# ScalarE computes the rounded normalised channels from the residual itself

**Profile.** One profiled execution on the slowest core, in us unless ns is written; L12 is line 12 of the kernel. 1 busy time (PEld: TensorE's weight loads), 2 busy tenths in 40 slices (PEclk: granted clock), 3 DMA queues, 4 the chain that ended last, 5 costly groups with the idle time before them and its releaser, 6 DMA issues.

```text
span 2897.5 us, 48870 instructions
## 1 busy us (share of the span) xinstructions
PE 2753.6 (95%) x15460; PEld 2275.5 (79%) x15460; DVE 2017.0 (70%) x3128; ACT 1814.6 (63%) x3147; POOL 1463.5 (51%) x825
## 2 busy tenths in 40 slices
PE   6899999999999999999999999999999999999978
PEld 4678877788787878878787787887878778787867
DVE  3786776767667586775867767677676866758653
ACT  3775765756667575665756657566675756657553
POOL 2654545545455454554545445454554545545442
PEclk9999999999999999999999999999999999999999
DMA  3220212102121021211202122021210212112000
GB/s 94 55 59 13 64 41 71 41 16 56 41 71 41 24 53 36 71 41 37 59 25 63 41 56 56 15 56 41 71 41 16 56 41 71 41 33 58 14 30 15
DMA packets 45931, 131.80 MB, mean 45 GB/s; under 512 B 8752, under 2 KB 10800, under 8 KB 45616
## 3 DMA queue, kind: packets, MB, share of 16 engines
q1 hardware_dynamic: 45616, 127.96, 17.0%
HBM read 35.66 MB, written 16.78 MB: 18 GB/s over the span
## 4 chain that ended last, share of the span: by engine, by line
issue 45%; POOL 37%; PE 12%; DVE 2%; DMA 2%; ACT 1%; SPq 1%; POOLq 1%; DVEq 0%; ACTq 0%
POOL probs L1012 32%; PE ring L474 7%; POOL chan_lo L1032 3%; PE acc L474 2%; POOL og_lo L1032 2%; PE tbank L622 2%; PE acc L656 1%; PE acc L654 1%; DMA q_st<-o_f 1%; DVE pt_lo L851 1%; DMA k_ll<-k_ll 1%; POOLq L1011 0%; DVE negmax L954 0%; POOL rstd L1021 0%; SPq L389 0%
## 5 line engine op out<-in xcount | busy, mean ns | idle before, releaser
L1012 POOL TENSOR_TENSOR probs<-probs,rden 128x1024 f32<-128x1024 f32 x640 | 1214.5, 1905 | 1221.5 <-DVE rden L960 1221.5
L693 ACT ACTIVATE pt_hi<-tbank 128x512 fp32r<-128x512 f32 x1280 | 701.1, 597 | 592.5 <-PE tbank L622 562.4
L851 DVE TENSOR_TENSOR pt_lo<-tbank,pt_hi 128x512 fp32r<-128x512 f32 x1280 | 821.1, 682 | 260.1 <-ACT pt_hi L693 256.3
L954 DVE TENSOR_REDUCE negmax<-ring 128x1 f32<-128x1024 f32 x640 | 778.9, 1217 | 145.9 <-PE ring L474 143.3
L701 ACT ACTIVATE probs<-ring,negmax 128x1024 f32<-128x1024 f32 x640 | 717.8, 1122 | 149.1 <-DVE negmax L954 144.7
L622 PEld LDWEIGHTS tbank<-ident_word,probs_word 128*128 128x128 f32 x5120 | 505.0, 140 | 192.6 <-DVE pt_lo L851 111.2
L622 PE MATMUL tbank<-ident_word,probs_word 128*128 128x128 f32 x5120 | 542.7, 245 | 65.7 <-DVE pt_lo L851 49.0
L474 PE MATMUL ring<-k_hh,q_st 128*128 128x512 f32 x1024 | 433.0, 423 | 14.5 <-DMA q_st<-o_f 4.2
L474 PE MATMUL ring<-k_ll,q_st 128*128 128x512 f32 x1024 | 403.5, 394 | 0.0
L656 PE MATMUL acc<-pt_lo,v_st 128*128 128x512 f32 x1024 | 401.4, 392 | 0.0
L654 PE MATMUL acc<-pt_hi,v_st 128*128 128x512 f32 x1024 | 400.5, 391 | 0.0
(11 more groups left out here) (105 smaller groups left out, 3553.7 us busy)
## 6 DMA issues: line engine op xcount, KB each, us to landing
k_hh<-k_hh SPq DMA_DIRECT2D x96, 256.0 KB, 2.9
k_ll<-k_ll SPq DMA_DIRECT2D x96, 256.0 KB, 4.3
resid<-in_x_dram SPq DMA_DIRECT2D x32, 512.0 KB, 4.4
out_dram<-resid SPq DMA_DIRECT2D x64, 256.0 KB, 2.2
x_stage<-in_x_dram SPq DMA_DIRECT2D x31, 512.0 KB, 3.3
q_st<-q_st SPq DMA_DIRECT2D x32, 256.0 KB, 3.6
q_st<-o_f SPq DMA_DIRECT2D x32, 256.0 KB, 3.9
q_st<-x_stage SPq DMA_DIRECT2D x32, 256.0 KB, 3.3
```

Of the source, the lines that this page charges most:

```text
L693: return nc.scalar.activation(dst, src, ACT.Identity, **kw)
L851: return nc.vector.tensor_tensor(dst, src, hi.bitcast(F32), ALU.subtract)
L954: nc.vector.tensor_reduce(negmax[:, b:b + 1], ring[at.ring_buffer(tile)][:, :], axis=AX.X, op=ALU.max, negate=True).then_inc(max_done, 1)
L1012: pool.tensor_tensor(probs[:, b, :], probs[:, b, :], rden[:, b:b + 1].to_broadcast([P, HW]), ALU.mult).then_inc(norm_done, 1)
```

**Timings so far.**

- time, median of 3 runs: 2907.91 us (2907.39 to 2912.09)
- profiled execution: its own time: 2899.28 us
- profiled execution: span: 2897.5 us
- granted TensorE clock, mean: 0.988
- TensorE matmul busy: 2753.6 us (95%)
- VectorE busy: 2017.0 us (70%)
- ScalarE busy: 1814.6 us (63%)
- GpSimd busy: 1463.5 us (51%)

**Task.**

```python
def group_norm(x, w, b):
    xg = x.reshape(B, GROUPS, C // GROUPS, H, W)
    mu = xg.mean(axis=(2, 3, 4), keepdims=True)
    var = xg.var(axis=(2, 3, 4), keepdims=True)
    xn = ((xg - mu) * jax.lax.rsqrt(var + EPS)).reshape(B, C, H, W)
    return xn * w[None, :, None, None] + b[None, :, None, None]

h = group_norm(x, norm_w, norm_b)
qkv = jnp.einsum('oc,bchw->bohw', qkv_w, h)
q, k, v = jnp.split(qkv, 3, axis=1)          # then q, k and v to (b, n, c), (b, c, n), (b, n, c)
attn = jax.nn.softmax(jnp.einsum('bnc,bcm->bnm', q, k) * C ** (-0.5), axis=-1)
out = jnp.einsum('bnm,bmc->bnc', attn, v)    # back to (b, c, h, w)
return x + jnp.einsum('oc,bchw->bohw', proj_w, out) + proj_b[None, :, None, None]
```

**Modification.** ScalarE's h0 and h1 read the residual `resid` and apply scale `ga` and shift `gb` themselves, so they wait for `ga` and `gb` and no longer for VectorE's full values. VectorE still makes the full values; GpSimd subtracts the rounded values from them as before, and now waits for both.

```diff
                 elif name in ("h0", "h1"):
                     cc = int(name[1])
-                    act.wait_ge(h_done, at.of("h_done", f"m{cc}"))
-                    if kind == BODY and cc == 0:
-                        act.wait_ge(ring_full, at.of("ring_full", "K1"))
-                    upper(chan_hi[:, cc, :], stage_of(name)).then_inc(split_hi, 1)
+                    if cc == 0:
+                        act.wait_ge(affine_done, at.of("affine_done", "affine"))
+                        if kind == BODY:
+                            act.wait_ge(ring_full, at.of("ring_full", "K1"))
+                    upper(chan_hi[:, cc, :], resid[:, cc, :], bias=gb[:, cc:cc + 1],
+                          scale=ga[:, cc:cc + 1]).then_inc(split_hi, 1)
...
                         pool.wait_ge(split_hi, at.of("split_hi", name))
+                        if name[0] == "h":
+                            pool.wait_ge(h_done, at.of("h_done", f"m{cc}"))
                         pool.tensor_tensor(lo[:, cc, cols], src, hi[:, cc, cols].bitcast(F32),
                                            ALU.subtract).then_inc(split_lo, 1)
```

**After the run.** Run time stayed within half a per cent, down by 0.44%.

| | before | after |
|---|---|---|
| time, median | 2907.39 us (2903.2 to 2912.09, 5 runs) | 2892.1 us (2888.26 to 2896.15, 5 runs) |
| ratio, 95% interval | | 0.9956 (0.9938 to 0.9974) |
| profiled execution, its own time | 2899.28 us | 2893.29 us |

The change makes the kernel faster by 0.44%, 15.3 us by the medians. The profiled execution of before happens to be 8 us under its median, so the two traces differ by 5.9 us of span only; the position of a product inside a pass, which hardly varies up to g0, is the better guide.

The account below looks back on a forecast made before the run. TensorE, busy 95% of the span, was taken to bound the kernel. Savings of 19 us (pt_lo waits), 4 us (less slowness) and at most 1.06 us (last image) summed to 24 us: 2884 us, between 2868 and 2900; faster 0.86.

Parts of the forecast that it names:

- ScalarE's two waits, 2.07 and 0.96 us, vanish: Changed part of each pass: affine values and K1 are there before k_hh ends, so ScalarE no longer waits for full channels.
- 1.25 us a pass, with `chan_lo` some 1.2 us earlier as the next limit: TensorE's pt_lo waits: about 0.4 and 1.2 us saved, 1.25 us counting GpSimd's chan_lo; 19 us over 15 passes.
- About 0.3 us a pass because TensorE is slow less often: Matmul behind the stall, taking 0.63 us: part of its slowness goes, about 0.3 us a pass, 4 us.
- ScalarE pays 0.06 us for scale and shift: ScalarE's 1.06 us pass gets a scale and bias for each partition: 0.06 us added each, from k_hh's 1.12 us.
- The last image gives at most 1.06 us: Last image, where the channels lie openly on the chain: a gain of at most 1.06 us.
- The way to the other side: Waits stay, ScalarE pays 0.06 us twice, full values lengthen some 0.5 us: 16 passes of 0.6 us, 2918 us; slower 0.04.

**Why the direction was right and the gain smaller than forecast.**

The main cause of the measured 15.3 us (ratio 0.9956, 0.9938 to 0.9974) is that the product g0, which needs all normalised channels in both parts, starts 1.04 us earlier in each of 15 passes: 10.40 instead of 11.44 us after ScalarE begins `k_hh` (the rounded K, just ahead of the changed steps), which makes 15.6 us. Of these, 11.4 us reached the scores behind g0 in the profiled executions, so the near match of 15.6 and 15.3 is partly chance; 11.4 us lies inside the measured interval (8 to 18 us). g0 starts earlier because both paths to it got shorter: the transposes behind ScalarE's `pt_hi`, and GpSimd's subtractions, the first of which no longer waits for a ScalarE pass that itself waited for VectorE. With ScalarE left as in the change, and only GpSimd's first subtraction put back to its old start, g0 went back to 11.44 us and nearly the whole gain was gone (2902.77 us, ratio 0.9998, 0.9987 to 1.0009).

- *ScalarE's two waits, 2.07 and 0.96 us, vanish; of the two TensorE waits for `pt_lo` behind them about 0.4 and 1.2 us are saved.* Right: they went from 0.91 to 0.41 us and from 1.82 to 0.66 us. But these savings alone are not the gain. With GpSimd held back, the second transposes still began 1.2 us earlier than in the kernel before, and the time did not fall. Before the change both paths to g0 ended together: halving the second subtraction in the kernel before let GpSimd finish 1.1 us earlier and left g0 where it was (2901.32 us, ratio 0.9996, 0.9984 to 1.0008).
- *1.25 us a pass, with `chan_lo` some 1.2 us earlier as the next limit.* The limit was named rightly and mis-sized: the second subtraction moved by 0.98 us and g0 by 1.04 us, so this term is 15.6 us at g0, not 19, and 11.4 us at the scores. The first subtraction now waits for VectorE's full values, which end 3.15 us after `k_hh` begins, and so gained 1.10 us; the normalisation behind it took 2.43 us in place of 2.34. TensorE now waits 0.58 us a pass for `chan_lo`.
- *About 0.3 us a pass because TensorE is slow less often.* This step failed, for want of the next limit in the sum. Half-clock stretches at g0 did fall, from 11 passes to 8 in the profiled executions (granted clock mostly 0.62 in such a stretch, both before and after). But where TensorE kept its full clock, the scores behind g0 then stood waiting for the DMA copies of `k_ll`, K's remainder, up to 1.6 us each and 7.5 us in all (0.8 us before). So the earlier g0 moved the scores only where the clock was halved, from 15.82 to 14.87 us after `k_hh` in the mean; at the full clock they started at 14.5 us before and after. Three passes, against one before, had a half-clock stretch further on. The wait that the change brought in, 0.58 us for `chan_lo` just ahead of g0, bears on the clock too: with the second subtraction halved that wait was gone, and g0 kept the full clock in all 15 passes, with full copies of K and with short ones.
- *The limit that the sum left out.* With the copies of K cut to a quarter of their columns (the others are left out) the wait for `k_ll` vanished and the changed kernel took 2883.61 us. Making g0 another 0.6 us earlier by halving the second subtraction gave nothing with full copies (2896.13 us, 28.1 us of waits for `k_ll`), but 2857.29 us with the short ones, with the full clock at g0 as a part of that. It also explains why holding back ScalarE's `pt_hi`, which put g0 0.4 us later, cost no time (2889.92 us): the scores behind g0 waited for `k_ll` in 10 of 15 passes, and TensorE kept its full clock at g0 in all 15.
- *ScalarE pays 0.06 us for scale and shift.* It pays 0.17 us: 1.23 against 1.06 us. The 0.06 us came from setting `k_hh`, read from PSUM with one bias (1.12 us), against a pass read from SBUF; a pass of that size from PSUM without a bias took 1.03 us. The longer pass costs nothing in the body, as ScalarE no longer holds the longer path.
- *The last image gives at most 1.06 us.* It gave 0.6 us: TensorE's wait for `chan_lo` there fell from 8.59 to 8.00 us, since ScalarE's longer pass, not VectorE's, now ends last.
- *The way to the other side, where the waits stay and VectorE's full values, made beside GpSimd's work, lengthen by 0.5 us.* It did not come: the second full values took 0.81 us in place of 1.27.

What stays open: the number of half-clock stretches differs between the traces, and the time of the changed kernel varies (2888 to 2896 us); that the one makes the other is likely, but not shown. The last two copies of K go out only when the first four have landed, which in the traces was 9.2 to 10.7 us after `k_hh` begins before the change and 9.2 to 10.0 us after it; why that varies is not shown.

**What to carry to other kernels.**

Where two engines feed one product, look for a second path that ends at the same moment before a gain is booked: the wait that the trace names is only the one that came last. After the nearest limit is passed, read on to the next wait of the busy engine, here the copies behind g0, since that one decides how much of an earlier start reaches the end. And time saved ahead of a landing that does not move with it is idle time, after which the clock may fall, as it did here after 2.24 us, and cost some of what was saved.

**What the runs showed of the hardware.**

- VectorE's scale-and-shift over 128x1024 values took 0.80 us alone, and about 1.27, 1.72 or 1.84 us when it was begun during a GpSimd instruction: in the kernel before, with `pt_hi` held back and with GpSimd held back, it ended 0.54 to 0.55 us after that GpSimd instruction did each time. The normalisation on GpSimd that began beside such a pass took 2.34 to 2.44 us in place of 1.89. So in these rows each was held up by the other's instruction. The Trainium skill, in its page "SBUF — State Buffer", section "SBUF: two separate sides", calls the port pair that VectorE and GpSimd share an exclusive lock: of a GpSimd instruction and a VectorE one that needs the pair (in a 2-port mode, or with two inputs in SBUF), the first to start holds it for the whole instruction, and the other blocks. The trace agrees for this VectorE instruction, with the numbers just given; which mode it ran in is not shown.
- A ScalarE pass over 128x1024 values took 1.06 us without operands for each partition, 1.12 us with a bias (from PSUM), and 1.23 us with a scale and a bias (from SBUF); without a bias it took 1.03 us from PSUM. The Trainium skill, in its page "ScalarE: Activation LUTs", section "What ACT_TABLE_LOAD costs", has each operand of one value per partition add about 93 ns to an ACTIVATE. Two of them would make 0.19 us, an estimate by that figure; the trace agrees, with 1.23 - 1.06 = 0.17 us.
- After TensorE had idled 2.24 us, the granted clock was 0.57 in the next 4 us, the lower of its two levels (1.2 GHz) for most of them. In the pass of the changed kernel shown above, after waits of 0.41, 0.66 and 0.58 us, it was 0.62 in the stretch of g0; the same three waits in another pass left it at 1.00. So the same waits can cost a half-clock stretch, about 1.6 us, or nothing. With the second subtraction halved the waits were 0.41 and 0.65 us, the third was gone, and the clock stayed at 1.00 at g0 in all 30 passes of two executions, while with the third wait it fell in 14 of 30.
